# A transformer's lead: raw rows projected with centred weights, squares summed side by side, an inverse root in nine steps

## What was changed

In the lead, TensorE multiplies a matrix of 1/128 with the projection weights, which gives each column's mean on every partition; VectorE subtracts it. The raw rows are transposed and projected with these centred weights, and the norm's scale is applied together with the bias. The identity and the projection weights get a semaphore of their own, as does the bias; the other constants are loaded and awaited later. The squares are written so that a head's eight values lie side by side. Preparation that the lead doesn't need stands behind the splits, and the key scale between sums and root. Every inverse root of the kernel has nine steps instead of eleven.

```diff
 FT = F // P
 NCONST = 5 * P + E * E + 1
 RSQRT_MAGIC = float(0x5F3759DF)
+ROOT_SERIES = (0.7235390878186373, 0.8288194372362971, 0.716321496373199, 0.6910453468623964)
 
 
 
...
         return bank, (i - first) * per[bank] + n
 
 
-RSQRT_STEPS = 11
+RSQRT_STEPS = 9
 LN_STEPS = 4 + 3 + 3 + 1 + RSQRT_STEPS
 
 
...
 
     s.did(v.tensor_scalar(half.bitcast(I32), x.bitcast(I32), 1, None, ALU.logical_shift_right))
     s.did(v.tensor_scalar(out.bitcast(I32), half.bitcast(I32), -1.0, RSQRT_MAGIC, ALU.mult, ALU.add))
-    for _ in range(3):
-        s.did(v.tensor_tensor(t, out, out, ALU.mult))
-        s.did(v.scalar_tensor_tensor(t, t, -0.5, x, ALU.mult, ALU.mult))
-        s.did(v.scalar_tensor_tensor(out, t, 1.5, out, ALU.add, ALU.mult))
-
-
-def layernorm(v, s, out, x, st, w, ready, halves=1):
+    s.did(v.tensor_tensor(t, out, out, ALU.mult))
+    s.did(v.scalar_tensor_tensor(t, t, -1.0, x, ALU.mult, ALU.mult))
+    s.did(v.tensor_scalar(half, t, 1.0, ROOT_SERIES[0], ALU.add, ALU.mult))
+    for constant in ROOT_SERIES[1:4]:
+        s.did(v.scalar_tensor_tensor(t, half if constant == ROOT_SERIES[1] else t, constant, half, ALU.add, ALU.mult))
+    s.did(v.scalar_tensor_tensor(out, t, 1.0, out, ALU.add, ALU.mult))
+
+
+def spread(v, s, x, st, w, halves=1):
 
     v.memset(w[:, 6], 0.0)
     for u in range(halves * HT):
...
     s.go(v.tensor_scalar(w[:, 4], w[:, 2], 1.0 / D, LN_EPS, ALU.mult, ALU.add))
     s.wait()
     s.did(v.tensor_tensor(w[:, 0], w[:, 3], w[:, 4], ALU.add))
+
+
+def layernorm(v, s, out, x, st, w, ready):
+
+    spread(v, s, x, st, w)
     rsqrt(v, s, w[:, 5], w[:, 0], w[:, 1], w[:, 2])
-    for half in range(halves):
-        for t in range(HT):
-            u = half * HT + t
-            ins = v.tensor_scalar(out[half][:, t], x[:, u], w[:, 6, u:u + 1], w[:, 5, u:u + 1], ALU.subtract, ALU.mult)
-        ins.then_inc(ready, 1)
+    for t in range(HT):
+        ins = v.tensor_scalar(out[:, t], x[:, t], w[:, 6, t:t + 1], w[:, 5, t:t + 1], ALU.subtract, ALU.mult)
+    ins.then_inc(ready, 1)
 
 
 def build(nc, x, w_qkvg, b_qkvg, qn_w, kn_w, w_o0, b_o0, w_gates, u_gates, b_gates, w_h, u_h, b_h, c_in,
...
         PHASES = [("lead", -1, 0, 1, 0, 0), ("grow", 0, 1, 1, 1, 0), ("steady", 1, B - 1, 1, 1, 1),
                   ("shrink", B - 1, B, 0, 1, 1)]
 
-        banks.phase("lead", 0, 1, [("xT0", 6), ("xT1", 7)] + [(f"m{u}{hp}", u) for hp in range(2) for u in range(HT)] +
+        banks.phase("lead", 0, 1, [("xT0", 6), ("xT1", 7), ("wm0", 4)] + [(f"m{u}{hp}", u) for hp in range(2) for u in range(HT)] +
                     [("q0", 4), ("k0", 5), ("q1", 6), ("k1", 7)])
         for name, b0, b1, has_front, has_att, has_post in PHASES[1:]:
             jobs = side_jobs(has_front, has_att, has_post)
...
         FRONT_STEPS = LN_STEPS + 3 + RSQRT_STEPS + 1 + 2 + 2
         LEAD_STEPS = HT + LN_STEPS + 2 + 1 + RSQRT_STEPS + 2 + 4 + 4 + LN_STEPS
         POST_STEPS = 1 + LN_STEPS + 1 + 2
-        CONST_LOADS, ACT_LOADS = 11, 6
+        CONST_LOADS, ACT_LOADS = 9, 5
         LATE_LOADS = 13
         ones_loaded = sem("ones_loaded"); shift_ready = sem("shift_ready"); shift_loaded = sem("shift_loaded"); shift_stored = sem("shift_stored")
         max_scores = sem("max_scores"); max_taken = sem("max_taken"); max_turned = sem("max_turned"); shift_steps = sem("shift_steps")
         s_prep2 = sem("s_prep2"); we_loaded = sem("we_loaded"); late_zeros = sem("late_zeros")
-        lead_squares = sem("lead_squares"); first_stored = sem("first_stored")
+        lead_squares = sem("lead_squares"); first_stored = sem("first_stored"); first_const = sem("first_const"); mean_weights = sem("mean_weights"); bias_loaded = sem("bias_loaded")
 
 
         with ExitStack() as part:
...
             FRONT2 = dict(xn=cut(0, (HT, D)), xnT=cut(1, (HN,)), qk=cut(2, (HT, 2 * D)), sq=cut(4, (HT, 2 * D)), split=cut(12, (SPLITS, 2, HN)),
                           st=st[:], w=work[:], gexp=gexp[:, 1])
             BOTH = dict(rr=cut(6, (4, 2, 2 * H0 * HT)), w=cut(8, (7, 2 * HT)), st=cut(9, (2 * HT, 6)))
+            one_over_d, centred = cut(10, (P,)), cut(11, (W0,))
             POST0 = dict(POST, tg=front[:, 3 * HN:6 * HN].rearrange("p (g q) -> p g q", g=3))
             POST2 = dict(att=xn, attT=xnT, x1n=front[:, 2 * HN:3 * HN].rearrange("p (t d) -> p t d", t=HT), st=stF[:], w=wF[:], tg=tg[:])
 
...
             @block.sync
             def _(sp):
                 sp.dma_start(X[:, 0:TB], x[0:N].rearrange("(t p) d -> p t d", p=P)).then_inc(x_first, 16)
-                loads = ((const_sb, consts), (wqkvg, w_qkvg), (c0, c_in), (bg3, b_gates), (ug3, u_gates))
+                sp.dma_start(const_sb[:, 0:P], consts[:, 0:P]).then_inc(first_const, 16)
+                sp.dma_start(wqkvg[:], w_qkvg).then_inc(first_const, 16)
+                loads = ((const_sb[:, P:], consts[:, P:]), (c0[:], c_in), (bg3[:], b_gates), (ug3[:], u_gates))
                 assert len(loads) + ACT_LOADS == CONST_LOADS
                 for dst, src in loads:
-                    sp.dma_start(dst[:], src).then_inc(s_const, 16)
+                    sp.dma_start(dst, src).then_inc(s_const, 16)
                 late_loads = ((wh, w_h), (uh, u_h), (bh, b_h), (wq1, w_q1), (wk1, w_k1), (wv1, w_v1), (wo1, w_o1), (fmq, fm_q), (fmk, fm_k),
                               (rmsw, rms_w), (wg, w_g))
                 assert len(late_loads) + 2 == LATE_LOADS
...
             @block.vector
             def _(v):
                 v.memset(row_max[:], 0.0).then_inc(max_taken, 1)
+                v.memset(one_over_d, 1.0 / D).then_inc(mean_weights, 1)
                 shifted = None
+
+                def scale_keys():
+                    v.wait_ge(s_const, 16 * CONST_LOADS)
+                    v.scalar_tensor_tensor(kscale[:], qnw[:], float(HD) ** -0.5, kscale[:], ALU.mult, ALU.mult).then_inc(s_prep, 1)
+                    v.wait_ge(s_prep, 1)
 
                 def prepare():
                     nonlocal shifted
-                    v.wait_ge(s_const, 16 * CONST_LOADS)
-
-                    v.scalar_tensor_tensor(kscale[:], qnw[:], float(HD) ** -0.5, kscale[:], ALU.mult, ALU.mult).then_inc(s_prep, 1)
 
                     v.tensor_scalar(ug3[:], ug3[:], 0.5, None, ALU.mult).then_inc(s_prep, 1)
 
...
 
                     def norm(self, ahead=0):
                         F = self.front
-                        layernorm(v, self.f, [F["xn"]], XX[:, bass.ds(self.TF + ahead * HT, HT)], F["st"], F["w"], xn_ready)
+                        layernorm(v, self.f, F["xn"], XX[:, bass.ds(self.TF + ahead * HT, HT)], F["st"], F["w"], xn_ready)
 
                     def norm_next(self):
                         self.norm(1)
...
                         k = self.product(f"m{u}")
                         v.tensor_tensor(self.front["qk"][:, u], ps[:, k, 0:2 * D], bqkvg[:, 0:2 * D], ALU.add)
                         v.tensor_tensor(VG[:, self.TF + u], ps[:, k, 2 * D:W0], bqkvg[:, 2 * D:W0], ALU.add).then_inc(free[k], 1)
-
-                    def biases(self):
-                        for u in range(HT):
-                            self.bias(u)
 
                     def head_norms(self):
                         f, qk, sq, rr = self.f, self.front["qk"], self.front["sq"], self.front["rr"]
...
 
                     def norm1(self):
                         A = self.post
-                        layernorm(v, self.q, [A["x1n"]], X[:, bass.ds(self.TP, HT)], A["st"], A["w"], x1n_ready)
+                        layernorm(v, self.q, A["x1n"], X[:, bass.ds(self.TP, HT)], A["st"], A["w"], x1n_ready)
 
                     def x1_copy(self):
                         k = self.product("x1T")
...
                         f = Steps(v, front_steps, 0, LEAD_STEPS)
                         one, two = (Half(name, b, n, f, None) for n in range(2))
                         v.wait_ge(x_first, 16)
-                        layernorm(v, f, [half.front["xn"] for half in (one, two)], X[:, 0:TB], BOTH["st"], BOTH["w"], xn_ready, 2)
-                        prepare()
-                        one.biases()
-                        two.biases()
+                        w = BOTH["w"]
+                        spread(v, f, X[:, 0:TB], BOTH["st"], w, 2)
+                        k = one.product("wm")
+                        v.tensor_tensor(centred, wqkvg[:], ps[:, k, 0:W0], ALU.subtract).then_inc(free[k], 1)
+                        rsqrt(v, f, w[:, 5], w[:, 0], w[:, 1], w[:, 2])
+                        v.wait_ge(bias_loaded, 16)
+                        for half in (one, two):
+                            for u in range(HT):
+                                k = half.product(f"m{u}")
+                                scale = w[:, 5, half.hp * HT + u:half.hp * HT + u + 1]
+                                v.scalar_tensor_tensor(half.front["qk"][:, u], ps[:, k, 0:2 * D], scale, bqkvg[:, 0:2 * D], ALU.mult, ALU.add)
```

(29 more changed lines are left out.)

## The computation

```python
def _layernorm(x, axis=-1, eps=1e-05):
    m = jnp.mean(x, axis=axis, keepdims=True)
    v = jnp.var(x, axis=axis, keepdims=True)
    return (x - m) / jnp.sqrt(v + eps)

def _rmsnorm(x, w):                       # over one head of 8
    xf = x.astype(jnp.float32)
    var = jnp.mean(xf * xf, axis=-1, keepdims=True)
    return (w * (xf * jax.lax.rsqrt(var + EPS))).astype(x.dtype)

# first sublayer, of _layernorm(x)
qg = x @ Wq + bq
Q, gate = (qg[..., :D], qg[..., D:])
K = x @ Wk + bk
V = x @ Wv + bv
...
Q = _rmsnorm(Q, qn_w)
K = _rmsnorm(K, kn_w)
scores = jnp.einsum('bhqd,bhkd->bhqk', Q, K) / jnp.sqrt(jnp.float32(HD))
attn = jax.nn.softmax(scores.astype(jnp.float32), axis=-1).astype(Q.dtype)
out = jnp.einsum('bhqk,bhkd->bhqd', attn, V)
...
x = x + _L0_attn_ref(_layernorm(x, axis=-1), ...)
x = x + _L0_ffn_ref(_layernorm(x, axis=-1), ...)
x = x + _L1_attn_ref(_layernorm(x, axis=-1), ...)
x = x + _L1_ffn_ref(_layernorm(x, axis=-1), ...)
```

## The kernel as it stood

| | us |
|---|---|
| time, median of three (lowest to highest) | 1058.72 (1058.41 to 1058.95) |
| the profiled execution's own time | 1059.59 |
| its span, first to last instruction | 1057.5 |
| TensorE busy | 926.6 (88%) |
| ScalarE busy | 682.7 (65%) |
| VectorE busy | 486.2 (46%) |

### Profiler output for the unedited kernel

One profiled execution on the slowest core, in us unless ns is written; L12 is line 12 of the kernel. 1 busy time (PEld: TensorE's weight loads), 2 busy tenths in 40 slices (PEclk: granted clock), 3 DMA queues, 4 the chain that ended last, 5 costly groups with the idle time before them and its releaser, 6 DMA issues.

```text
span 1057.5 us, 19671 instructions
## 1 busy us (share of the span) xinstructions
PE 926.6 (88%) x6551; PEld 484.5 (46%) x6551; DVE 486.2 (46%) x1653; ACT 682.7 (65%) x959; POOL 161.0 (15%) x183
## 2 busy tenths in 40 slices
PE   3289999999999999999999997989798979899980
PEld 1123232333333333333332333667666668799880
DVE  6805325263453453463311325464848475633334
ACT  1078999888888888888888982433343435445560
POOL 3000000000000000000000020000060507577641
PEclk9589999999999999999999999899989889899995
DMA  5330321402302303313803300000010144468886
GB/s 161 76 104 2 118 95 71 142 2 90 122 0 92 119 0 108 103 46 102 254 26 102 109 1 1 1 1 2 1 43 2 42 153 137 152 205 274 271 267 241
DMA packets 65018, 101.44 MB, mean 96 GB/s; under 512 B 8093, under 2 KB 43812, under 8 KB 64936
## 3 DMA queue, kind: packets, MB, share of 16 engines
q1 hardware_dynamic: 59376, 90.50, 26.9%
q0 software_dynamic: 4320, 8.53, 2.3%
q10 hardware_dynamic: 1248, 1.45, 0.6%
HBM read 57.72 MB, written 47.86 MB: 100 GB/s over the span
## 4 chain that ended last, share of the span: by engine, by line
PE 64%; DVE 11%; ACT 9%; issue 8%; SPq 3%; DMA 3%; ACTq 1%; DVEq 0%; POOL 0%; POOLq 0%
PE ps L1619 17%; PE ps L1605 14%; ACT prob L1378 6%; PE ps L1750 4%; PE ps L1735 4%; PE ps L1795 3%; PE ps L1572 2%; PE ps L1569 2%; PE ps L1719 2%; PE ps L1714 2%; PE ps L1518 2%; PE ps L1830 2%; PE ps L1496 2%; DVE prob L1255 1%; DVE st L1131 1%
## 5 line engine op out<-in xcount | busy, mean ns | idle before, releaser
L1378 ACT ACTIVATE prob<-ps 128x1024 f32<-128x1024 f32 x512 | 495.7, 1022 | 109.8 <-PE ps L1605 102.6
L1619 PE MATMUL ps<-prob,V_st 128*32 128x512 f32 x2048 | 275.0, 609 | 0.0
L1605 PE MATMUL ps<-QK_st 32*128 32x512 f32 x1024 | 205.5, 500 | 27.5 <-ACT prob L1378 14.3
L1605 PEld LDWEIGHTS ps<-QK_st 32*128 32x128 f32 x1024 | 79.7, 183 | 174.9 <-ACT prob L1378 137.6
L779 POOL COPY V_st<-VG 128x256 f32<-128x256 f32 (+1 forms) x16 | 6.8, 430 | 552.7 <-PE ps L1619 538.0
L839 POOL DMA_INDIRECT yrows<-prob,home_int x71 | 70.4, 992 | 44.7 <-DVE home_int L1207 23.5
L831 POOL DMA_INDIRECT xrows<-xrow,idx x64 | 63.1, 986 | 84.2 <-DVE idx L1306 65.9
L1619 PEld LDWEIGHTS ps<-prob,V_st 128*32 128x32 f32 x2048 | 40.5, 108 | 63.2 <-issue 62.9
L1067 DVE RECIPROCAL rden<-ps 128x16 f32<-128x16 f32 x32 | 8.2, 255 | 124.2 <-PE ps L1661 124.2
L1255 DVE TENSOR_TENSOR prob<-ps,const_sb 128x512 f32<-128x512 f32 x64 | 39.7, 682 | 15.6 <-PE ps L1830 15.2
L921 DVE TENSOR_TENSOR front<-ps,bqkvg 128x256 f32<-128x256 f32 x28 | 11.8, 423 | 75.3 <-PE ps L1518 72.9
(11 more groups left out here) (317 smaller groups left out, 1303.4 us busy)
## 6 DMA issues: line engine op xcount, KB each, us to landing
xrows<-pad SPq DMA_DIRECT2D x8, 2376.0 KB, 9.8
QK_st<-packed_weights SPq DMA_DIRECT2D x24, 578.0 KB, 4.6
QK_st<-qk_rows SPq DMA_DIRECT2D x124, 96.0 KB
front<-packed_weights SPq DMA_DIRECT2D x15, 578.0 KB, 4.5
qk_rows<-split SPq DMA_DIRECT2D x12, 512.0 KB, 3.4
packed_weights<-in_w SPq DMA_DIRECT2D x2, 2048.0 KB
prob<-yrows SPq DMA_DIRECT2D x8, 512.0 KB, 7.1
tg<-packed_weights SPq DMA_DIRECT2D x7, 578.0 KB, 4.7
```

What stands on the lines that cost most here:

```text
L1378: act.activation(prob[:, n % PROBS], S[:, n % 2], ACT.Exp).then_inc(probs_ready, 1)
L1605: mm = pe.matmul(S[:, n % 2, j], K_st[rows, i, kt * P:(kt + 1) * P], Q_st[rows, i, qh * HN:(qh + 1) * HN], start=True, stop=True)
L1619: mm = pe.matmul(O[VW * j:VW * (j + 1), qh], V_st[:, i, kt, j], prob[:, (2 * slot + j // 2) % PROBS, j % 2], start=(kt == 0), stop=(kt == ...
```

## Expected

It took one chain to bound the kernel until the first scores, then TensorE and ScalarE busy to the end. Lead -6.8 us and late norms' roots likely -2 gave 1049.9 us, 8 times in 10 between 1047.0 and 1053.3.

## On the chip

Change in run time: -1.1%.

The changed kernel took 1046.41 us (median of four runs, 1044.09 to 1049.21), beside 1058.57 us for the kernel before. The ratio is 0.9887 with a 95% interval of 0.9861 to 0.9913. Timed again later, it took 1048.30 us (six runs) beside 1058.70: 0.9911 (0.9888 to 0.9935). The profiled execution took 1045.63 us, its span is 1043.8 us and the mean granted clock 0.949.

The account below looks back on a forecast made before the run.

Parts of the forecast that it names:

- TensorE's earlier start: Lead: projections begin near 11.2 us instead of 15.47, biases end near 18.7 instead of 23.2: -4.5 us.
- The sums: Lead: two sums reading eight values 16 bytes apart, 1.97 us each, take about 1.1 when contiguous: -1.6 us.
- this loss: Lead: ScalarE's squares, written with a stride, take twice as long and hold the second sum back by 1 us.
- The key scale: Lead: the key scale now stands on the path: +0.3 us.
- the wide root: Lead: two of eleven steps less and one cheaper save about 1.0 us.
- The preparation moved behind the splits: Lead: some 2 us of preparation moves to where VectorE has several microseconds before the DMA ends: 0.
- what the lead saves should move everything behind it: After the first scores: TensorE and ScalarE are busy to the end, so the lead's -6.8 us should carry through.
- The discount on the tail's roots: Late norms: eight small roots on the chain, at most -3.2 us, likely -2, since another engine may be close behind.
- the term that stood at nothing: TensorE's granted clock: no gain was counted; it appeared only as a way to a slower time.
- The rival that was named: Attention: TensorE's granted clock about 1.5% lower after the earlier start, 1062 us; any slower result had chance 0.02.

## Looking back

### Why the forecast fell short: the tail's roots were discounted, and nothing was put down for the clock

**The main cause is what was named, in two parts that add up.** The rearranged lead by itself, with the old roots, brought the kernel to 0.9952 of its time (1053.28 us), and the nine-step roots by themselves to 0.9953 (1054.53 us). Together the two ratios give 0.9905; measured were 0.9887 in the first four runs and 0.9911 in six when the whole change was timed again later. So some 5 us come from the lead's order and 5 us from the roots; neither needs the other. Of the roots' gain 1.05 us lie in the lead's wide root, the rest mostly in the tail. The forecast was 8.8 us, 6.8 in the lead and 2 in the tail, to 1049.9 us. It was low by 3.4 against the first measurement, which lies 0.6 us below its range (1047.0 to 1053.3), and by 1.6 against the repeat, which lies in it. What it lacks is above all a term for TensorE's clock, some 3 us by the estimate below.

**TensorE's earlier start was right.** It was said that projections could begin at 11.2 us and biases end at 18.7; they began at 11.51 and ended at 18.51, 4.70 us earlier. How much earlier varies with the landing of the weights and the rise of TensorE's clock: with the rearranged lead alone the first matmul started 0.24 us later, the first eight projection matmuls took 4.10 us instead of 3.52, and the biases ended at 19.26. The scaled bias takes longer (0.48 and 0.36 us a tile for 0.42 and 0.30), which costs nothing: TensorE delivers a projection only every 0.7 us.

**The sums were over-counted.** 1.6 us were expected and the stretch from the biases' end to the next step shrank by 0.46. The mechanism was right: with a head's squares side by side the sum fell from 1.97 to 1.21 us (1.1 expected). But ScalarE now writes with a stride of 32 bytes, and a square took 2.02 us instead of 1.06, so VectorE waited 0.96 us for the second. Before (start us, us, engine, line, operation, out<-in), the square of the first half and the step behind the sums:

```profile
20.64 1.06 ACT L1357 ACTIVATE front<-front 128x1024 f32<-128x1024 f32 x1 [4.65 <-DVE VG L922]
...
27.09 0.29 DVE L1029 TENSOR_SCALAR prob<-prob 128x256 f32<-128x256 f32 x1
...
54.84 0.80 PE L1605 MATMUL ps<-QK_st 32*128 32x512 f32 x4 [8.66 <-DMA QK_st<-qk_rows]
```

The forecast named this loss, with its 1 us, but only as a risk, and left it out of the sum. The Trainium skill ("SBUF — State Buffer", "Door 1: The DMA port swizzle", in a note on 16-byte lines) says that consecutive accesses within one line run at full bandwidth and that crossing to a new one costs; both durations agree with that, the read of 16-byte steps that became quick and the write of 32-byte steps that became slow.

**The rest of the lead came out close.** The key scale cost 0.32 us as expected, the wide root saved 1.05 (1.0 expected). The preparation moved behind the splits was free: VectorE and TensorE had ended it by 43.6 us, and the chain waited for the DMA until 48.06. The stores and loads were 0.44 us shorter than before, which nobody had counted. Sum at the first scores (the last row above is theirs before; after, they start at 48.51 us): 6.33 us, 6.8 forecast.

**Attention gives 1.0 us back.** Between the first scores and about 566 us the gain shrinks from 6.33 to 5.33 in five steps of 0.1 to 0.4 us. The first lies at the transposes of the next batch's rows, before which TensorE stayed longer at its lower clock (eight value matmuls took 1.75 us after and 1.50 before); the other four lie at the transposes of the attention's outputs. The step "what the lead saves should move everything behind it" left that out. The last four, some 0.8 us together, came again in three other profiled executions, of the whole change and of two variants of its tail, but not with the rearranged lead alone; why was not traced further.

**The discount on the tail's roots failed.** The forecast found all eight small roots on the chain, at most 3.2 us, and then took 2, "since another engine may be close behind". None was: in the trace the shift grows at each of the eight by 0.3 to 0.4 us, 3.1 in all, and at no other engine is that given back there. One of them in the chain that ended last, from the root's first step to the step behind it (start us, us, what), before and then after:

```profile
740.27 0.18 DVE w L282
...
742.48 0.17 DVE w L1146
```

```profile
731.17 0.18 DVE w L283
...
732.99 0.17 DVE w L1164
```

With eleven steps put back in these eight roots alone, the kernel took 1052.03 us, 3.7 more than the whole change (1048.30). When the roots were computed twice, 14.4 us of steps cost about 22. But the discount, 1.1 us, is not what put the time outside the range: the lead came 0.5 us short of the forecast and attention gave 1.0 back, so that all terms at their measured durations give 8.4 us (6.33 - 1.0 + 3.1), less than the 8.8 forecast.

**The step that failed most is the term that stood at nothing: TensorE's clock.** The forecast had TensorE's clock only as a way to a slower time. TensorE's granted clock has two levels, 1.2 and 2.4 GHz, and in the tail, where TensorE waits for the other engines again and again, it falls and rises. Where that happens decides what the same matmuls cost. TensorE's timeline before (start us, us, engine, line, operation, out<-in, idle before), then of the same instructions after:

```profile
745.08 0.63 PE L1714 MATMUL ps<-const_sb,xrow 128*128 128x128 f32 x4 [0.56 <-ACT split L1391]
746.04 1.92 PE L1719 MATMUL ps<-wg,ones 128*128 128x8 f32 x16 [0.33 <-ACT ones L1391]
747.82 1.07 PE L1864 MATMUL ps<-const_sb,split 128*128 128x128 f32 x8
748.72 3.35 PE L1769 MATMUL ps<-XX,wh 128*128 128x512 f32 x4
751.86 2.15 PE L1783 MATMUL ps<-C,uh 128*128 128x512 f32 x4
```

```profile
735.59 0.63 PE L1740 MATMUL ps<-const_sb,xrow 128*128 128x128 f32 x4 [0.35 <-ACT split L1411]
736.55 1.92 PE L1745 MATMUL ps<-wg,ones 128*128 128x8 f32 x16 [0.34 <-ACT ones L1411]
738.33 1.07 PE L1890 MATMUL ps<-const_sb,split 128*128 128x128 f32 x8
739.24 1.88 PE L1795 MATMUL ps<-XX,wh 128*128 128x512 f32 x4
740.96 1.88 PE L1809 MATMUL ps<-C,uh 128*128 128x512 f32 x4
```

The four matmuls that read `XX` and `wh` took 3.35 us before and 1.88 after, though TensorE's waits ahead of them are much alike (0.56 and 0.33 us before, 0.35 and 0.34 after): here the gain of the whole grows by 1.5 us for a lower clock that fell elsewhere. It is not all gain; some 20 us later the changed kernel has the longer stretch and gives 1.3 back. By the clock records of the profiled pair the tail has 58.0 us at the lower level before and 51.2 after. In attention the kernel before has one such stretch and the changed kernel none. The windows of about the same 40 us of work, before (columns: length; busy us and instructions of PE, PEld, DVE, ACT, POOL; granted clock; DMA share; GB/s) and after:

```profile
core 0: us, PE busy (x) PEld busy (x) DVE busy (x) ACT busy (x) POOL busy (x), PEclk, DMA share, GB/s
550.00:590.00 40.00, 38.31 (x242) 12.17 (x242) 11.71 (x42) 34.31 (x37) 0.40 (x1) 0.96 0.31 107
```

```profile
544.00:584.00 40.00, 37.64 (x246) 12.41 (x246) 11.29 (x40) 35.49 (x39) 0.40 (x1) 1.00 0.30 106
```

The shift goes from -5.33 to -6.80 us across it. So the profiled pair shows 13.8 us where the durations give about 8.4; some 4 us of the difference are the clock, and 1.1 came late in the experts' stretch, where the shifts jump by up to 1.0 us either way. The 1.5 us in attention are not the change's: of six other profiled executions, of its parts and variants and of the whole change again, five have one such stretch, near 241, 392, 545, 562 and 564 us, and one has none. The Trainium skill ("TensorE: Matmul & The Clock Gate", "Part 1: The HAM clock gate") says that the window which the chip watches runs free of the kernel's start; that low stretches fall in different places in executions of nearly the same work agrees with it.

All timed executions together say how much the clock is worth beyond one pair: in 36 of the kernel before its mean is 0.9446, in ten of the whole change 0.9491, with mean times of 1058.6 and 1047.8 us. With two levels that is some 117 and 106 us at the lower one. Within the executions of one and the same kernel, an execution with 10 us less at the lower level is some 3 us quicker (a line through 90 executions in nine series). So, as an estimate from these figures, some 3 of the 10.7 us are the clock's, and the other 7.5 are near the 8.4 of the durations.

**Is part of the clock's gain a result of shorter roots?** With roots twice as long it clearly is: the tail's time at the lower level rose from 51.2 to 81.9 us. For the two steps of this change it was not shown: the tail with eleven steps in its small roots had 47.8 us at the lower level in one profiled execution, as much as the whole change with nine on the same chip. The two kernels with eleven steps everywhere, the one before and the one with the rearranged lead alone, had 58.0. Over all executions, eleven steps in the tail's small roots came with a mean clock of 0.9468 (eleven, 0.940 to 0.950) and nine with 0.9492 (six, 0.946 to 0.952): by these some 5 us more at the lower level, but the ranges overlap. The scatter of single executions is as large as the effect, so this stays open within about 3 us of the kernel's time.

**The rival that was named didn't occur.** It was a granted clock some 1.5% lower in attention after the earlier start, with 1062 us; the clock there was 1.00 but for single short stretches. Its price was also too high: 1.5% of the 584 us of attention before are 8.8 us, which gives 1058.7.

### What to carry to other kernels

When a short chain of dependent small steps stands on the path of every unit and TensorE waits for it, count it in full: eight times 0.4 us arrived, and a chain twice as long cost more than its steps (22 us for 14.4), with 31 us more of TensorE at its lower clock. Before a layout change is credited with the reader's gain, price the writer's side: here 0.76 us saved per sum were paid with 0.96 per square, on another engine but with a wait between them. A range for a kernel whose TensorE goes idle again and again must be as wide as its clock's scatter: three runs within 0.5 us had hidden that single executions of the same kernel spread over 6.8.

### What the runs showed that was not expected

- The kernel before took 1058.41 to 1058.95 us in three runs, but 1054.43 to 1061.20 in twenty later ones.
- ScalarE's square of 128x1024 floats takes 1.06 us with contiguous output and 2.02 us with 32-byte steps in its output; VectorE's sum of eight takes 1.97 us with 16-byte steps in its input and 1.21 with none.
- Within the executions of one kernel the time follows the clock: the two quickest of the kernel before (1054.43 and 1054.75 us) had a mean granted clock of 0.949, the two slowest (1061.20 and 1060.99) 0.943.
- Doubling eight chains of nine 0.2 us steps cost about 22 us rather than 14.4, with TensorE's time at the lower clock in the tail up from 51.2 to 81.9 us.
